# Edge stage of a graph network: destination rows and scattered sums by bf16 one-hot products in place of gathers and fp32 products; node and encoder stages rearranged

**Trace summary.** How to read it: one execution, slowest core, us unless ns; L and a number is a source line. 1 busy time by engine, 2 the same in 40 slices (tenths; PEclk the granted TensorE clock), 3 DMA queues, 4 the chain that set the end, 5 groups by cost and what they waited for, 6 DMA issues and landing times. The chain is left out here.

```text
span 6505.9 us, 82830 instructions
## 1 busy us (share of the span) xinstructions
PE 4564.3 (70%) x28079; PEld 3710.7 (57%) x28079; DVE 3935.4 (60%) x10760; ACT 2700.7 (42%) x5827; POOL 2941.3 (45%) x3036
## 2 busy tenths in 40 slices
PE   0541366666666667756666777776778779999996
PEld 0431144444444457756656666665666667888885
DVE  4999533333333358821115888887888886666663
ACT  0010011111111112133335777766777766766764
POOL 1000576767676701000005666656666646555551
PEclk9555555555555578889998999888998989999997
DMA  3001811111111112222224555544554543333331
GB/s 70 1 1 45 70 11 10 10 10 10 10 10 10 10 36 66 72 82 87 85 88 130 153 157 156 155 141 137 152 156 151 156 140 99 100 99 98 99 98 42
DMA packets 439426, 523.62 MB, mean 80 GB/s; under 512 B 201897, under 2 KB 334611, under 8 KB 438803
## 3 DMA queue, kind: packets, MB, share of 16 engines
q1 hardware_dynamic: 331219, 374.11, 19.0%
q0 software_dynamic: 94976, 133.29, 10.6%
q10 hardware_dynamic: 12768, 10.44, 0.5%
HBM read 332.02 MB, written 193.16 MB: 81 GB/s over the span
## 5 line engine op out<-in xcount | busy, mean ns | idle before, releaser
L2639 POOL DMA_INDIRECT l_row<-scratch_xa,fast_rho_i x1176 | 1142.5, 972 | 1556.6 <-POOLq L133 773.4
L2735 ACT ACTIVATE l_norm<-l_pre,l_mean 128x128 f32<-128x128 f32 x2352 | 937.2, 480 | 139.2 <-DVE l_mean L2807 139.2
L2653 PE MATMUL l_psY<-l_hot,l_row 128*128 128x171 f32 (+1 forms) x3528 | 632.8, 333 | 243.0 <-DVE l_hot L2780 163.1
L2657 PE MATMUL l_psY<-l_diag,l_xt 128*128 128x128 f32 x4704 | 651.7, 297 | 211.2 <-DMA l_xt<-scratch_xa 109.2
L2653 PEld LDWEIGHTS l_psY<-l_hot,l_row 128*128 128x128 f32 x3528 | 581.3, 207 | 307.8 <-DVE l_hot L2780 180.8
L2657 PEld LDWEIGHTS l_psY<-l_diag,l_xt 128*128 128x128 f32 x4704 | 615.1, 210 | 247.9 <-issue 230.9
L2639 POOL DMA_INDIRECT l_row<-scratch_xb,fast_rho_i x588 | 588.5, 1001 | 361.9 <-issue 162.6
L2668 PE MATMUL l_psO<-k_w_conv,l_yT 128*128 128x128 f32 x4704 | 701.1, 293 | 0.0
L2120 POOL DMA_INDIRECT g_row<-scratch_rows,fast_src_i x588 | 555.9, 945 | 288.4 <-issue 153.3
L2668 PEld LDWEIGHTS l_psO<-k_w_conv,l_yT 128*128 128x128 f32 x4704 | 588.9, 197 | 143.2 <-issue 143.2
L2791 DVE TENSOR_TENSOR l_pre<-l_psO,l_xt 128x1024 f32<-128x1024 f32 x294 | 358.9, 1221 | 479.3 <-PE l_psO L2668 479.2
(11 more groups left out here) (308 smaller groups left out, 8071.6 us busy)
## 6 DMA issues: line engine op xcount, KB each, us to landing
l_xt<-scratch_xa SPq DMA_DIRECT2D x196, 512.0 KB
scratch_xa<-f_xo SPq DMA_DIRECT2D x98, 512.0 KB
scratch_xb<-l_xo SPq DMA_DIRECT2D x98, 512.0 KB
l_xt<-scratch_xb SPq DMA_DIRECT2D x98, 512.0 KB
scratch_xa<-l_xo SPq DMA_DIRECT2D x98, 512.0 KB
l_row<-scratch_xa,fast_rho_i POOLq DMA_INDIRECT x1176
scratch_rows<-q_row ACTq DMA_DIRECT2D x14, 728.0 KB
j_row<-scratch_rows SPq DMA_DIRECT2D x14, 728.0 KB
```

The source lines that it names most:

```text
L2639: pool.indirect_dma_start(row[h][:, b, :], None, T[old][:, :], bass.IndirectOffsetOnAxis(ap=F["rho_i"][:, s:s + 1], axis=0)).then_inc(rows ...
L2653: t.matmul(y[:, CUT[b]:CUT[b + 1]], row[k % 3][:, b, :], hot[h][:, b, 0:wide_of(b)], start=b % 3 == 0, stop=False, skip_group_check=True)
L2657: last = t.matmul(y[:, s * P:(s + 1) * P], xt[k % 3][:, s, :], diag[h][:, s, :], start=False, stop=s % 4 == 3, skip_group_check=True)
L2735: last = nc.scalar.activation(norm[h][:, s, :], pre[h][:, s, :], ACT.Identity, bias=mn[:, 1, s:s + 1], scale=mn[:, 5, s:s + 1])
```

**Timings so far.**

| what | value |
|---|---|
| time, median of 3 runs | 6518.93 us (6513.4 to 6519.63) |
| the profiled execution | 6507.73 us, span 6505.9 us |
| mean granted clock of TensorE | 0.781 of full speed |
| busy: TensorE matmul / VectorE / ScalarE / GpSimd | 4564.3 / 3935.4 / 2700.7 / 2941.3 us |
| gathers of the edge stage (L2120), 1176 in all | 555.9 us (sources) + 558.8 us (destinations) busy |

**Reference program.**

```python
# N = 100000 nodes of 16 features, E = 150000 sorted edges; h = relu(layernorm(x))
def reflection(a, b):
    return relu(concatenate([a, b], axis=1) @ W1.T + b1) @ W2.T + b2      # 32 -> 64 -> 16
F_s = householder(reflection(xs, xd))          # xs = h[src], xd = h[dst]; householder(v) = I - 2 v v^T / |v|^2
F_d = householder(reflection(xd, xs))
L_sd = -einsum('eki,ekj->eij', F_s, F_d)
coef = deg_inv_sqrt[src] * deg_inv_sqrt[dst]
out = h - zeros.at[src].add(coef * (L_sd @ xd)) - zeros.at[dst].add(coef * (L_sd^T @ xs))
x = x + relu(out)
# then: layernorm, relu, encoder 16 -> 128 -> 128, three graph convolutions of width 128, decoder 128 -> 16
```

**Patch.** The destination's row is no longer gathered. phase_rows2 also writes the first 18 numbers of each row as three bf16 parts (ends); the edge stage loads the group's own rows (three parts of 18, beside 64 columns of zeros), broadcasts the group's slot keys to all partitions, makes one-hot matrices in bf16 (picks), and two bf16 products for each block (128 and 43 rows deep) lay the destination's parts under the transposed source row. The reflection's weights are repeated for the three parts (w_meet), and a product with a matrix of two columns (choose) gives back the destination's two scales. Messages are scaled on VectorE, cut in three bf16 parts, and summed by a bf16 one-hot; a product with three stacked identities turns the sums back and adds the parts. The work of a group is spread over seven turns. In the node stage two weight matrices are added once ahead of the loop, the two reflections by the same vector are one, squares and the last relu go to ScalarE, and the stages of a block are spread over three turns. In the encoder loads run further ahead, with four buffers. The diff, cut to its core:

```diff
@@ phase_rows2, GpSimd
+            def thirds(k):
+                h = k % 2
+                pool.wait_ge(first_ready, k + 1)
+                if k >= 1:
+                    pool.wait_ge(parts_ready, k)
+                pool.tensor_tensor(left[:, :, :], row[h][:, :, 0:FD], part[h][:, :, 0:FD], ALU.subtract).then_inc(cut, 1)
+                pool.wait_ge(cut, 2 * k + 1)
+                pool.tensor_copy(part[h][:, :, FD:2 * FD], left[:, :, :]).then_inc(cut, 1)
+                pool.wait_ge(cut, 2 * k + 2)
+                pool.tensor_tensor(part[h][:, :, 2 * FD:3 * FD], left[:, :, :], part[h][:, :, FD:2 * FD], ALU.subtract).then_inc(parts_ready, 1)
...
@@ phase_meet
+    RR = 6
-        row = [sb(f"row{h}", [P, BK, 2, TW], F32) for h in range(3)]
-        rowT = [sb(f"rowT{h}", [2 * TW, BK, P], F32) for h in range(2)]
+        row = [sb(f"row{h}", [P, BK, TW], F32) for h in range(RR)]
+        near = [sb(f"near{h}", [P, BK, MW], BF16) for h in range(3)]
+        far = [sb(f"far{h}", [HI, BK, MW], BF16) for h in range(3)]
+        keyb = [sb(f"keyb{h}", [P, BK * P], F16) for h in range(3)]
+        pick = [sb(f"pick{h}", [P, BK * P], BF16) for h in range(2)]
+        pick_far = [sb(f"pick_far{h}", [HI, BK * P], BF16) for h in range(2)]
+        rowT = [sb(f"rowT{h}", [MW, BK, P], F32) for h in range(3)]
...
+                sp.dma_start(keyb[h][:, :], T["keyrow"][k * BK:(k + 1) * BK, :].rearrange("s p -> (s p)").partition_broadcast(P)).then_inc(keys_ready[h], 16)
...
+                    first = k * 1024 + a * 512
+                    nodes = T["ends"][first:first + 3 * 171, :].rearrange("(b q) f -> q b f", q=171)
+                    sp.dma_start(near[h][:, 3 * a:3 * a + 3, ENDS:MW], nodes[0:P, :, :]).then_inc(nodes_ready[h], 16)
+                    sp.dma_start(far[h][:, 3 * a:3 * a + 3, ENDS:MW], nodes[P:P + HI, :, :]).then_inc(nodes_ready[h], 16)
...
-                h = k % 3
-                if k >= 3:
-                    pool.wait_ge(row_used, k - 2)
-                    pool.wait_ge(rowT_ps, k - 2)
+                h = k % RR
+                if k >= RR:
+                    pool.wait_ge(row_used, k - RR + 1)
+                    pool.wait_ge(rowT_ps, k - RR + 1)
                 for b in range(BK):
                     c = k * BK + b
-                    for a, name in ((0, "src_i"), (1, "dst_i")):
-                        pool.indirect_dma_start(row[h][:, b, a, :], None, T["rows"][:, :],
-                                                bass.IndirectOffsetOnAxis(ap=F[name][:, c:c + 1], axis=0)).then_inc(rows_ready[h], 16)
+                    pool.indirect_dma_start(row[h][:, b, :], None, T["rows"][:, :],
+                                            bass.IndirectOffsetOnAxis(ap=F["src_i"][:, c:c + 1], axis=0)).then_inc(rows_ready[h], 16)
 
         @block.tensor
         def _(pe):
             t = nc.tensor
 
+            def turn_rows(k):
+                pe.wait_ge(pick_ready, k + 1)
+                pe.wait_ge(nodes_ready[k % 3], 64 * (k // 3) + 64)
+                pe.wait_ge(rows_ready[k % RR], (k // RR + 1) * 16 * BK)
+                if k >= 1:
+                    pe.wait_ge(rowT_ready, k)
+                for b in range(BK):
+                    t.matmul(psT[:, b, :], near[k % 3][:, b, :], pick[k % 2][:, b * P:(b + 1) * P], start=True, stop=False, skip_group_check=True)
+                    t.matmul(psT[:, b, :], far[k % 3][:, b, :], pick_far[k % 2][:, b * P:(b + 1) * P], start=False, stop=True, skip_group_check=True)
+                    last = t.transpose(psT[0:TW, b, :], row[k % RR][:, b, :], K["ident"][:, :])
+                last.then_inc(rowT_ps, 1)
+
+            def first_product(k):
+                pe.wait_ge(rowT_ready, k + 1)
+                if k >= 1:
+                    pe.wait_ge(hid_ready, k)
+                for q, n in ((0, 4), (4, 2)):
+                    last = t.matmul(psH[:, q:q + n, :].rearrange("p j n -> p (j n)"), K["w_meet"][:, :],
+                                    rowT[k % 3][:, q:q + n, :].rearrange("p j n -> p (j n)"), start=True, stop=True)
+                last.then_inc(hid_ps, 1)
+
+            def second_product(k):
+                pe.wait_ge(hid_ready, k + 1)
+                if k >= 1:
+                    pe.wait_ge(vec_used, k)
+                for b in range(BK):
+                    t.matmul(psO[:, b, :], rowT[k % 3][:, b, :], choose[:, :], start=True, stop=True)
+                    last = t.matmul(psV[:, b, :], hid[k % 2][:, b, :], K["w_ref_out"][:, :], start=True, stop=True)
+                last.then_inc(vec_ps, 1)
+
...
-                    last = t.matmul(psA[:, CUT[b]:CUT[b + 1]], msg[h][:, b, :], hot[h][:, b, 0:wide_of(b)], start=b % 3 == 0, stop=True, skip_group_check=True)
+                    last = t.matmul(psA[:, CUT[b]:CUT[b + 1]], msg[k % 3][:, b, :], hot[k % 3][:, b, 0:wide_of(b)], start=b % 3 == 0, stop=True, skip_group_check=True)
                 last.then_inc(sum_ps, 1)
...
+            def turn_sums(k):
...
-                at = sumT[h][:, :].rearrange("f (p s) -> f s p", s=8)
+                at = sumT[k % 2][:, :].rearrange("f (p s) -> f s p", s=8)
                 for s in range(8):
-                    last = t.transpose(psF[:, s, :], at[:, s, :], K["ident"][0:D0, 0:D0])
+                    last = t.matmul(psF[:, s, :], at[:, s, :], ident3[:, :], start=True, stop=True)
                 last.then_inc(turned_ps, 1)
...
@@ phase_meet, TensorE order of one turn
+            for k in range(G + 6):
+                if k >= 5 and k < G + 5:
+                    sums(k - 5)
+                if k >= 6:
+                    turn_sums(k - 6)
+                if 2 <= k < G + 2:
+                    first_product(k - 2)
+                if 3 <= k < G + 3:
+                    second_product(k - 3)
                 if 1 <= k < G + 1:
...
+                    turn_rows(k - 1)
...
@@ phase_meet, VectorE
+            def picks(k):
+                dve.wait_ge(keys_ready[k % 3], 16 * (k // 3) + 16)
...
-                    dve.wait_ge(sum_ps, k - 1)
-                v.tensor_tensor(F["w"][:, c], rs[:, :, D0 + 1], rd[:, :, D0 + 1], ALU.mult)
-                v.tensor_tensor(F["back"][:, c, :], rs[:, :, D0 + 2:TW], spread(F["dst1"][:, c], 8), ALU.is_equal)
-                v.tensor_tensor(F["forth"][:, c, :], rd[:, :, D0 + 2:TW], spread(F["src1"][:, c], 8), ALU.is_equal)
-                st.link(v.scalar_tensor_tensor(coef[h][:, :], rs[:, :, D0], 2.0, rd[:, :, D0], ALU.mult, ALU.mult))
+                    dve.wait_ge(rowT_ps, k - 1)
+                v.tensor_scalar(pick[k % 2][:, :], keyb[k % 3][:, :], F["pcol"][:, 0:1], None, ALU.is_equal)
+                v.tensor_scalar(pick_far[k % 2][:, :], keyb[k % 3][0:HI, :], F["pcol"][0:HI, 1:2], None, ALU.is_equal).then_inc(pick_ready, 1)
+
+            def hots(k):
+                if k >= 3:
+                    dve.wait_ge(sum_ps, k - 2)
                 for b in range(BK):
                     n = wide_of(b)
-                    last = v.tensor_scalar(hot[h][:, b, 0:n], F["iota"][:, 0:n], F["key"][:, k * BK + b:k * BK + b + 1], coef[h][:, b:b + 1],
-                                           ALU.is_equal, ALU.mult)
+                    last = v.tensor_scalar(hot[k % 3][:, b, 0:n], K["iota"][:, 0:n], F["key"][:, k * BK + b:k * BK + b + 1], None, ALU.is_equal)
                 last.then_inc(hot_ready, 1)
+
+            def reflect(k):
...
+                v.tensor_copy(oth[:, :, :], psO)
...
-                v.tensor_tensor(msg[h][:, :, :], mid[:, :, :], p1[:, :, :], ALU.subtract).then_inc(msg_ready, 1)
+                st.link(v.tensor_tensor(mid[:, :, :], mid[:, :, :], p1[:, :, :], ALU.subtract))
+                st.link(v.tensor_tensor(whole[:, :, :], mid[:, :, :], spread(coef[:, :], D0), ALU.mult))
+                st.link(v.tensor_copy(ms[:, :, 0:D0], whole[:, :, :]))
+                st.link(v.tensor_tensor(whole[:, :, :], whole[:, :, :], ms[:, :, 0:D0], ALU.subtract))
+                st.link(v.tensor_copy(ms[:, :, D0:2 * D0], whole[:, :, :]))
+                v.tensor_tensor(ms[:, :, 2 * D0:3 * D0], whole[:, :, :], ms[:, :, D0:2 * D0], ALU.subtract).then_inc(msg_ready, 1)
+
+            picks(0)
+            for k in range(G + 3):
+                if k + 1 < G:
+                    picks(k + 1)
+                if 2 <= k < G + 2:
+                    hots(k - 2)
+                if k >= 3:
+                    reflect(k - 3)
...
@@ phase_nodes2, TensorE
-                            t.matmul(psH[n % 2][:, u, :], K["w_self_a"][:, u, :], hT[:, g, :], start=True, stop=False)
-                            last = t.matmul(psH[n % 2][:, u, :], K["w_self_b"][:, u, :], hT[:, g, :], start=False, stop=True)
+                            last = t.matmul(psH[n % 2][:, u, :], w_both[:, u, :], hT[:, g, :], start=True, stop=True)
...
@@ phase_nodes2, VectorE
-                st.link(v.tensor_scalar(inv[:, :], inv[:, :], 1e-24, None, ALU.max))
```

(138 more changed lines are left out.)

250 lines of the change are left out of this document (147 added, 103 removed).

**Forecast.** Edge stage bound almost equally by a round trip and GpSimd; savings of 660 us (edges), 160 us (nodes) and 110 us (encoder), less 40 us (rows), sum to 890 us: 5630 us, range 5440 to 5950.

**Effect.** Run time went down by 0.59%.

The kernel takes 6477.44 us (median of 4 runs, 6475.81 to 6484.71) against 6518.17 us before: a ratio of 0.9941, 95% interval 0.9924 to 0.9958. That is 41 us faster, not 890. The profiled execution spans 6482.8 us against 6505.9 us, 23.1 us less, and the two traces show where these come from. Each stage is measured from the first record of one of its tiles to that of the next stage's.

A forecast was written before the change was run, and what follows sets the result against it.

The forecast's parts named there:

- 890: Whole kernel: predicted saving in us, the sum over the edge, node, encoder and rows stages, giving 5630 us.
- a group of about 9.5 us: Edge stage: a group falls from 16.2 us to about 9.5 us, saving 98 x 6.7 = 660 us.
- GpSimd and the round trip no longer bind: Edge stage: 12 gathers a group, 15.0 us, become 6, 7.5 us, and the round trip is opened.
- TensorE's work, about 15 us at 1.2 GHz: Edge stage: TensorE's work a group, some 15 us at 1.2 GHz and 8 us at 2.4 GHz.
- turning the rows, called cheap: Edge stage: TensorE's rows and sums become cheap bf16, while its fp32 small products grow.
- TensorE nearly always busy, so the higher level: Edge stage: with TensorE nearly always busy, the higher clock level is expected, as in the encoder, 0.91.
- an estimated 9 us of VectorE: Edge stage: compares, message steps and a PSUM copy raise VectorE from 6.1 us a group to 9 us.
- Rows stage, +40 us for GpSimd's three steps on the parts: Rows stage: the three parts made on GpSimd cost 40 us.
- Node stage, -160 us: Node stage: a block falls from 29.7 us to about 18 us, 14 x 11.5 = 160 us saved.
- Encoder, -110 us: Encoder: the 2.65 us load wait goes, ScalarE's relu leaves 1.1 us gained, 98 x 1.1 = 110 us.
- the other side: Edge stage: clock stays low, one-hots and TensorE wait mutually, 19.5 us a group; kernel 6610 us; chance of slower 0.06.

**Why the prediction was wrong.**

The main cause: in the edge stage TensorE became the only bound, at its lower clock level, and the change gave it more to do than it took away (busy 11.2 us of a group before, 17.1 after). The prediction had said that 6 gathers instead of 12 and an opened round trip would leave a group of about 9.5 us instead of 16.2, because TensorE, almost always busy, would run at 2.4 GHz. A group took 17.1 us, with TensorE busy without a gap and its products as slow as before (the reflection's second product 401 ns after, 403 before). Leaving out the six products a group that give back the destination's scales shortened the group by 2.7 us and the kernel to 6195.76 us; turning the sums with eight transposes instead of eight fp32 products as well brought it to 11.5 us and 5899.13 us. Each time what TensorE was spared came off the group.

Point by point:

- *GpSimd and the round trip no longer bind.* Right: GpSimd waits 135.8 of 200 us, and once it has started TensorE waits for others 4.2 us in 1674.7. That this pays was wrong, since the next bound stood at 17 us.
- *TensorE's work, about 15 us at 1.2 GHz.* Near, 2 us too small. The scales (2.6 us) were sized well; so was turning the sums, 3.9 us (16 instructions at 0.23 us are 3.7); the miss is turning the rows, called cheap, 4.5 us instead of the 1.5 us of the six transposes before, since each block now takes three products, each with its own weights.
- *TensorE nearly always busy, so the higher level.* This step failed, and it carries the miss: 98 groups times the 7.6 us between 9.5 and 17.1 are 745 us, of which 5.5 us a group lie between 9.5 and the prediction's own 15 us at 1.2 GHz, and the rest is the work that was sized too small. TensorE was busy in 600 of 600 us and stayed slow. (The 9.5 us stood just above an estimated 9 us of VectorE; VectorE was busy 7.0 us a group, which cost nothing either way.) What raised the level was not more work as such but another kind: with 14 fp32 products of 128 columns a group added to that lighter kernel (no scale products, transposes for the sums) TensorE ran at 2.4 GHz (second product 236 ns instead of 382), and the edge stage was 55 us shorter and the kernel 34 us faster with more to do. The Trainium skill, page "TensorE: Matmul & The Clock Gate", section "Why this matters for your kernels", advises keeping TensorE continuously busy for the highest matmul throughput; 1670 us of that left this stage at the lower level. With 32 such products a group added to the whole change the level rose only among them (7441.69 us), so what the whole change would take at 2.4 GHz throughout was not seen and stays open. Half of the time at 1.2 GHz would not be reached even then, as the eight products that turn the sums were as slow at either level: by an estimate that keeps their 3.9 us and halves the other 13.2, a group would take 10.5 us and not 8.
- *The stage's start* was left out of the sum: the loads of keys and nodes are issued behind a load of 100352 single numbers, and TensorE starts 72 us into the stage instead of 21, some 52 us.
- *Rows stage, +40 us for GpSimd's three steps on the parts.* +48, near in size by luck: GpSimd waits between its steps, and what grew is VectorE's own work beside them, one subtraction from 1092 to 2901 ns, together 2.8 us in each of 14 blocks.
- *Node stage, -160 us.* -49. VectorE's steps went as said (16.1 us busy a block, 17.4 by the prediction's terms), but the squares moved to ScalarE stand in its queue ahead of relus that TensorE needs, and TensorE waited up to 5.7 us a block. Putting one square and its root behind the relus alone gave 63 us of the stage back (6413.38 us). What holds the rest was not tried; TensorE is busy there 249 of 280 us, at a mixed clock, 0.65 on record.
- *Encoder, -110 us.* -153. The wait for the load is gone, and the relu ends the next one, 1.50 us, as was said; the size was too small, which goes with the recorded clock, 0.91 before and 1.00 after, and with the encoder's products behind that wait, 317 ns before and 281 after. That the clock makes the whole of it was not tried.

So the chance of 6% for the other side, a slower kernel, was too small for its cause: the forecast named a clock that stays low, but gave it little weight. It had put 19.5 us on such a group, with TensorE and the one-hots waiting for each other; VectorE did wait for TensorE, but TensorE waited for nobody, so that its own work set the group. That the kernel did not come out slower it owes to the encoder and the nodes (201 us gained), against 179 us lost in the edge and rows stages.

**What to carry to other kernels.**

When a change takes the bound away from one engine, cost the next engine's whole group at the clock it has now in that stage, and count a gain from a higher level as a chance of its own. An fp32 product of 2 or 16 columns cost here as much as one of 32 (0.43 to 0.49 us at 1.2 GHz, with weight loads back to back), so a product used to pick or add a few numbers is dear; look for it first when TensorE is full. Work moved to another engine's queue can hold what never waited for it, as the squares on ScalarE did, and loads put behind an old slow load seem to do the same: read what stands ahead in that queue. And look at what runs beside new work on an idle engine: VectorE's steps slowed when GpSimd got some.

**What the runs showed of the hardware.**

TensorE ran back to back for 1670 us at the lower level (each of the 1176 records of the reflection's second product 400 to 402 ns), and 14 wide fp32 products a group lifted a lighter form of the same stage, without the scale products and with transposes for the sums, to the higher one for good, so that it did more in less time (10.9 us a group instead of 11.5).

The weight loads of the products that turn the sums, 48 rows deep and read with a stride of 8 numbers, take the same at either level, while those of the added products beside them follow it. With 32 wide products a group added to the whole change, first the one that turns the sums (columns: shortest, median, longest ns, first and last start):

```profile
L2283 PEld LDWEIGHTS g_psF<-g_ident,g_sumT x240: 308/320/333, 1404.0 to 1798.4; 48*128 48x128 f32 x120
```

and in the same run the added one beside it:

```profile
L2282 PEld LDWEIGHTS g_psF<-k_ident x360: 186/285/339, 1403.6 to 1797.7; 128*128 128x128 f32 x180
```

That the stride is the cause was not tried. The eight transposes that read the same weights in the lighter kernel show it too: their weight load has a median of 203 ns without the 14 wide products, at the lower level, and 203 ns with them, at the higher. A VectorE subtraction of 128x896 fp32 numbers took 1092 ns alone and 2901 ns while GpSimd worked on numbers of about that size beside it; what the two share was not tried. Last, behind a load of 392 KB, one number at a time, the issue of the next load on the same queue took 60.24 us.
